# The causal mask moved from the row-max operation of VectorE into the rough-score accumulation of TensorE

### Which function is being tuned?

```python
def _attn(q, k, v, causal):
    scale = 1.0 / math.sqrt(q.shape[-1])
    s = jnp.einsum('bhqd,bhkd->bhqk', q, k) * scale
    if causal:
        mask = jnp.tril(jnp.ones((Tq, Tk), dtype=bool))
        s = jnp.where(mask, s, jnp.finfo(s.dtype).min)
    return jnp.einsum('bhqk,bhkd->bhqd', jax.nn.softmax(s, axis=-1), v)
...
a1 = _attn(q, k1, v1, causal=True)     # 16 heads of 32 + 64
a2 = _attn(q, ks, vs, causal=False)    # 32 selected keys
a3 = _attn(q, kw, vw, causal=True)
out = g[:, 0] * a1 + g[:, 1] * a2 + g[:, 2] * a3
```

### What does the change do?

A bf16 copy of the identity matrix and of the mask's triangular block is made once. Each portion of rough scores gets one more matmul, identity times mask, that is accumulated onto the scores in PSUM: over the two diagonal 128-column blocks of a late bank (256 columns), over the whole 512 columns of an early bank. The matmuls of one bank form one accumulation group. VectorE then takes all maxima of a bank in one plain `tensor_reduce` of 512 columns, six in each step where there were 16 custom operations; the reduce waits on its semaphore directly. The semaphore counts are adapted (7 increments for a step instead of 17).

```diff
@@ -833,7 +833,8 @@
         v1 = [sb(f"v1{i}", [P, NT, HG * VH]) for i in range(G)]
         vw = [sb(f"vw{i}", [P, NT, HG * VH]) for i in range(2)]
         mtok = sb("mtok", [P, NT, P])
-        junk = sb("junk", [P, 16, T], BF16)
+        identb = sb("identb", [P, P], BF16)
+        maskb = sb("maskb", [P, HG, P], BF16)
         prob = [sb(f"prob{i}", [P, HG, 2, TQ]) for i in range(2)]
         prob2 = sb("prob2", [P, T])
         lden = sb("lden", [P, 3, T])
@@ -849,7 +850,7 @@
 
         sel_bank = [x[:, :, :].rearrange("p a c -> p (a c)") for x in (av, dn)]
 
-        names = ("sk_ps sk_used sk_nope sv_done sk_tok skT_ps skt_done mtok_zero rows_set xt_in nt_in nk_in lat_in wl_in kr_in res_in out_done "
+        names = ("sk_ps sk_used sk_nope sv_done sk_tok skT_ps skt_done mtok_zero mask_set rows_set xt_in nt_in nk_in lat_in wl_in kr_in res_in out_done "
                  "pq pkw kn_ps trq_ps trk_ps qn_ps kwn_ps mx_ps mT_ps sc_ps s2_ps av_ps av2_ps op_ps "
                  "rq rk q_copied k_copied q_add k_add kn_copied kr_copied k1b_ready ksb_ready qb_ready kwb_ready qt_ready kt_ready qn_rows kn_rows mrow "
                  "max_op exp_done masked vbd_ready g_ready log2 rec2 log13 rec13 n13 n2 att13 att_ready out_ready gate pgate").split()
@@ -1042,7 +1043,7 @@
                 def rough(b, g, u):
 
                     st = step(b, g)
-                    done = st * 17 + 4
+                    done = st * 7 + 4
                     if u == 0:
                         pe.wait_ge(s["qb_ready"], st + 1)
                         pe.wait_ge(s["ksb_ready"], st + 1)
@@ -1052,14 +1053,16 @@
                         pe.wait_ge(s["kwb_ready"], st + 1)
 
                     def late(i, bank):
-                        nc.tensor.matmul(bank[:, 0:T], qb[:, i, P:T], k1b[:, i, :], start=True, stop=True)
-                        return nc.tensor.matmul(bank[:, T:2 * T], qb[:, i, P:T], kwb[:, i, :], start=True, stop=True)
+                        nc.tensor.matmul(bank[:, 0:T], qb[:, i, P:T], k1b[:, i, :], start=True, stop=False)
+                        nc.tensor.matmul(bank[:, T:2 * T], qb[:, i, P:T], kwb[:, i, :], start=False, stop=False)
+                        diagonal = bank[:, :].rearrange("p (j c) -> p j c", c=T)[:, :, P:T]
+                        return nc.tensor.matmul(diagonal, identb[:, :], maskb[:, 0:2, :], start=False, stop=True)
 
                     def early(i, bank):
                         for j in range(2):
-                            nc.tensor.matmul(bank[:, j * T:j * T + P], qb[:, i + j, 0:P], k1b[:, i + j, 0:P], start=True, stop=True)
-                            last = nc.tensor.matmul(bank[:, j * T + P:j * T + T], qb[:, i + j, 0:P], kwb[:, i + j, 0:P], start=True, stop=True)
-                        return last
+                            nc.tensor.matmul(bank[:, j * T:j * T + P], qb[:, i + j, 0:P], k1b[:, i + j, 0:P], start=(j == 0), stop=False)
+                            nc.tensor.matmul(bank[:, j * T + P:j * T + T], qb[:, i + j, 0:P], kwb[:, i + j, 0:P], start=False, stop=False)
+                        return nc.tensor.matmul(bank[:, :], identb[:, :], maskb[:, :, :].rearrange("p i c -> p (i c)"), start=False, stop=True)
 
                     if u == 0:
                         for t in range(NT):
@@ -1072,21 +1075,21 @@
                         pe.wait_ge(s["max_op"], done + 1)
                         last = early(0, mx[0])
                     if u == 3:
-                        pe.wait_ge(s["max_op"], done + 3)
+                        pe.wait_ge(s["max_op"], done + 2)
                         last = late(1, mx[1])
                     if u == 4:
-                        pe.wait_ge(s["max_op"], done + 7)
+                        pe.wait_ge(s["max_op"], done + 3)
                         last = late(2, mx[0])
                     if u == 5:
-                        pe.wait_ge(s["max_op"], done + 9)
+                        pe.wait_ge(s["max_op"], done + 4)
                         last = early(2, mx[1])
                     if u == 6:
-                        pe.wait_ge(s["max_op"], done + 11)
+                        pe.wait_ge(s["max_op"], done + 5)
                         last = late(3, mx[0])
                     last.then_inc(s["mx_ps"], 1)
 
                 def max_transposes(b, g):
-                    pe.wait_ge(s["max_op"], step(b, g) * 17 + 17 + 4)
+                    pe.wait_ge(s["max_op"], step(b, g) * 7 + 7 + 4)
                     for t in range(NT):
                         last = nc.tensor.transpose(mx[0][:, t * P:(t + 1) * P], mtok[:, t, :], ident)
                     last.then_inc(s["mT_ps"], 1)
@@ -1135,7 +1138,7 @@
                 def weigh_selected(b, g, prep):
                     st, par = step(b, g), g % 2
                     if prep:
-                        pe.wait_ge(s["max_op"], (st + 1) * 17 + 15 + 4)
+                        pe.wait_ge(s["max_op"], (st + 1) * 7 + 6 + 4)
                     pe.wait_ge(s["exp_done"], (st + 2) * EXPS)
                     pe.wait_ge(s["vbd_ready"], st + 1)
                     nc.tensor.matmul(mx[1][:, 0:T], vbd[par][:, :, :].rearrange("p i c -> p (i c)"), prob2[:, :], start=True, stop=True)
@@ -1240,6 +1243,7 @@
                     q_project(0, 1, t)
                 selected("next q")
                 kw_project(0, 1)
+                pe.wait_ge(s["mask_set"], 2)
                 for u in range(7):
                     rough(0, 0, u)
                     if u == 2:
@@ -1456,28 +1460,19 @@
 
                 def maxima(b, g, part):
                     st = step(b, g)
-                    done = [(0, 1, 7, 11)[part]]
-
-                    def row_max(bank, at, width, t, i, branch):
-                        n = done[0] - 1
-                        nc.vector.tensor_tensor_reduce(out=junk[:, n, 0:width], in0=bank[:, at:at + width],
-                                                       in1=cst("mask")[:, T - width:T], scale=1.0, scalar=-3e38, op0=ALU.add, op1=ALU.max,
-                                                       accum_out=mtok[:, t, 32 * i + branch:32 * i + branch + 1]).then_inc(s["max_op"], 1)
-                        done[0] += 1
 
                     def late(u, i, bank):
-                        wait_alone(dve, s["mx_ps"], st * 7 + u + 1, s["gate"])
-                        row_max(bank, 0, T, 1, i, BR1)
-                        row_max(bank, T, T, 1, i, BR3)
+                        dve.wait_ge(s["mx_ps"], st * 7 + u + 1)
+                        nc.vector.tensor_reduce(mtok[:, 1, 32 * i + BR1:32 * i + BR3 + 1], bank[:, :].rearrange("p (j c) -> p j c", c=T),
+                                                X, ALU.max).then_inc(s["max_op"], 1)
 
                     def early(u, i, bank):
-                        wait_alone(dve, s["mx_ps"], st * 7 + u + 1, s["gate"])
-                        for j in range(2):
-                            row_max(bank, j * T, P, 0, i + j, BR1)
-                            row_max(bank, j * T + P, P, 0, i + j, BR3)
+                        dve.wait_ge(s["mx_ps"], st * 7 + u + 1)
+                        nc.vector.tensor_reduce(mtok[:, 0, :].rearrange("p (i c) -> p i c", c=32)[:, i:i + 2, BR1:BR3 + 1],
+                                                bank[:, :].rearrange("p (i j c) -> p i j c", i=2, c=P), X, ALU.max).then_inc(s["max_op"], 1)
 
                     if part == 0:
-                        dve.wait_ge(s["max_op"], st * 17 + 4)
+                        dve.wait_ge(s["max_op"], st * 7 + 4)
                         dve.wait_ge(s["mx_ps"], st * 7 + 1)
                         nc.vector.tensor_reduce(mtok[:, :, :].rearrange("p t (i c) -> p t i c", c=32)[:, :, :, BR2],
                                                 mx[0][:, 0:NT * HG * KEEP].rearrange("p (t i c) -> p t i c", i=HG, c=KEEP), X, ALU.max).then_inc(s["max_op"], 1)
@@ -1579,6 +1574,8 @@
                 selected("start")
                 rotate_q(0, 0)
                 nc.vector.memset(mtok[:, :, :], 0.0).then_inc(s["mtok_zero"], 1)
+                nc.vector.tensor_copy(identb[:, :], ident).then_inc(s["mask_set"], 1)
+                nc.vector.tensor_copy(maskb[:, :, :], cst("mask")[:, P:T].unsqueeze(1).to_broadcast([P, HG, P])).then_inc(s["mask_set"], 1)
                 selected("q")
                 rotate_k(0, 0)
                 selected("k")
```

### Where does the old version spend its time?

The page is one execution under the profiler, slowest core; times in us unless marked ns, Lnnn a source line. Parts: engine busy times, 40 slices in busy tenths (PEclk is TensorE's granted clock), DMA queues, the critical chain, the costliest instruction groups (busy, mean ns, idle before and its releaser), DMA issues.

```text
span 1572.3 us, 42336 instructions
## 1 busy us (share of the span) xinstructions
PE 1480.4 (94%) x13034; PEld 1185.4 (75%) x13034; DVE 1259.7 (80%) x4401; ACT 921.8 (59%) x2313; POOL 603.2 (38%) x1000
## 2 busy tenths in 40 slices
PE   4999999999689999999999999999999999999997
PEld 3888888888467777777777777777777777777775
DVE  5675657666578888988888898988888898888883
ACT  4444434443456666666666676666666666666664
POOL 4100000002335544554445444544455455544543
PEclk9999999999899999999999999999999999999999
DMA  6301111110411000010101001010100001010100
GB/s 176 92 28 44 44 44 30 37 38 1 111 47 29 21 22 27 11 36 3 34 10 29 19 18 34 5 34 3 34 18 21 26 12 36 3 34 7 32 12 5
DMA packets 81518, 49.90 MB, mean 32 GB/s; under 512 B 26960, under 2 KB 74448, under 8 KB 81456
## 3 DMA queue, kind: packets, MB, share of 16 engines
q1 hardware_dynamic: 81456, 49.17, 11.3%
HBM read 30.91 MB, written 17.83 MB: 31 GB/s over the span
## 4 chain that ended last, share of the span: by engine, by line
PE 30%; DVE 23%; ACT 11%; issue 10%; DVEq 1%; SPq 0%; POOL 0%; ACTq 0%; DMA 0%; POOLq 0%
PE av L1132 6%; ACT qt L1305 5%; PE pj L979 5%; DVE junk L1463 5%; DVE qt L1425 5%; DVE kw L1430 5%; PE dn L1132 4%; PE sc L1105 3%; PE mx L1148 2%; DVE qb L1420 2%; ACT vw L1265 2%; PE mx L1091 2%; PE sc L1106 1%; PE mx L1055 1%; ACT rden L1288 1%
## 5 line engine op out<-in xcount | busy, mean ns | idle before, releaser
L1625 POOL TENSOR_SCALAR_AFFINE_SELECT prob<-prob 128x256 f32<-128x256 f32 x512 | 229.6, 472 | 434.8 <-ACT prob L1310 434.8
L1463 DVE CUSTOM_DVE_ANT_0 junk<-mx,const 128x128 bf16<-128x128 f32 (+1 forms) x1024 | 303.4, 353 | 15.8 <-PE mx L1056 15.1
L1310 ACT ACTIVATE prob<-sc 128x384 f32<-128x384 f32 x512 | 235.3, 485 | 104.2 <-PE sc L1106 100.9
L694 PE MATMUL ph<-xhl,w 128*128 128x512 f32 x864 | 226.6, 412 | 8.3 <-DVE hid L524 8.0
L379 ACT ACTIVATE silu<-ph 128x512 f32<-128x512 f32 x144 | 85.3, 597 | 200.1 <-PE ph L694 199.9
L1305 ACT COPY qt<-mx 32x256 f32<-32x256 f32 x256 | 92.8, 362 | 184.5 <-PE mx L1091 179.9
L694 PEld LDWEIGHTS ph<-xhl,w 128*128 128x128 f32 x864 | 161.8, 194 | 46.4 <-DVE hid L524 11.2
L1105 PE MATMUL sc<-qt,k 128*128 128x256 f32 x512 | 164.6, 403 | 16.0 <-ACT prob L1310 14.4
L524 DVE TENSOR_TENSOR hid<-ph,silu 128x512 f32<-128x512 f32 x144 | 97.0, 689 | 86.3 <-ACT silu L379 84.9
L1617 POOL TENSOR_TENSOR tok_k<-rcos_k,rsin_k 128x256 f32<-128x256 f32 x128 | 118.4, 946 | 103.4 <-DVE rsin_k L1406 103.4
L1105 PE MATMUL sc<-qt,kw 128*128 128x256 f32 x512 | 156.7, 388 | 0.0
(11 more groups left out here) (191 smaller groups left out, 3403.6 us busy)
## 6 DMA issues: line engine op xcount, KB each, us to landing
xt_d<-xhl SPq DMA_DIRECT2D x16, 256.0 KB, 2.5
nt_d<-nhl SPq DMA_DIRECT2D x16, 256.0 KB, 2.6
a_nt<-nt_d SPq DMA_DIRECT2D x16, 256.0 KB, 2.7
a_nk<-nt_d SPq DMA_DIRECT2D x16, 256.0 KB, 2.6
a_xt<-xt_d SPq DMA_DIRECT2D x16, 256.0 KB, 2.7
vc<-vs_d SPq DMA_DIRECT2D x256, 4.0 KB, 1.5
ks_d<-s_kt SPq DMA_DIRECT2D x16, 192.0 KB, 2.4
ks<-ks_d SPq DMA_DIRECT2D x64, 48.0 KB, 1.8
```

What stands on the lines that cost most here:

```text
L694: last = nc.tensor.matmul(ph[:, 2 * c + j, :], w[wi], x[xi], start=(n == 0), stop=(n == 2))
L1310: nc.scalar.activation(prob[g % 2][:, i, j, :], sc[:, j, 0:TQ], ACT.Exp, scale=SCALE).then_inc(s["exp_done"], 1)
L1463: nc.vector.tensor_tensor_reduce(out=junk[:, n, 0:width], in0=bank[:, at:at + width], in1=cst("mask")[:, T - width:T], scale=1.0, scalar=- ...
L1625: ins = nc.gpsimd.affine_select(out=at[j], in_=at[j], compare_op=ALU.is_ge, fill=0.0, base=0, pattern=[[0, 2], [1, P]], channel_multiplier=-1)
```

### What were the times without the change?

| what | before |
|---|---|
| time, median of 3 runs (lowest to highest) | 1574.94 us (1572.92 to 1574.96) |
| time of the profiled execution | 1574.02 us |
| its span in the trace | 1572.3 us |
| TensorE matmul busy | 1480.4 us, 94% |
| VectorE busy | 1259.7 us, 80% |
| ScalarE busy | 921.8 us, 59% |
| GpSimd busy | 603.2 us, 38% |
| the 1024 row-max operations (L1463) | 303.4 us, 353 ns each |
| granted TensorE clock, mean of the span | 0.989 of full speed |

### What was expected?

The prediction took the attention loop to be bound by TensorE's path: 0.88 us of masks less 0.45 us of gaps, 0.43 us a step times 64, about 27 us slower, less a little for undercounted gaps: 1600 us, range 1580 to 1614 us.

### What happened to the run time?

Change in run time: +2.3%.

The changed kernel takes 1611.11 us (median of four runs, 1609.1 to 1611.51) against 1574.68 us before (also four runs): 36.4 us more, a ratio of 1.0231 with a 95% interval of 1.0213 to 1.0249. Its profiled execution has a span of 1607.4 us for 1572.3 us.

What follows compares the result with a forecast made beforehand.

Steps and rivals of the forecast that it cites:

- What bounds the stage: Attention loop, 64 steps: TensorE, ScalarE, VectorE, back to TensorE; VectorE's saved time counts only where TensorE waits for a bank.
- the mask matmuls stand on TensorE's path: Between VectorE's casts and the next transposes: four late masks 0.44 us, two early ones 0.44 us, 0.88 us a step added.
- VectorE's saving: Row maxima on VectorE: six 512-column reduces of about 690 ns, 4.1 us a step, replace 16 operations of 5.6 us.
- the size of the gaps: TensorE's waits for row maxima, drains counted out: 0.35 us true gaps plus 0.1 us filled, 0.45 us a step gained.
- the 0.1 us: Gap on TensorE before the first early portion, filled by the mask matmul ahead of it: 0.1 us a step.
- the 0.35 us: Estimated true gaps where TensorE's weight loads wait for row maxima, drains behind running matmuls excluded: 0.35 us a step.
- the table of waits: Profile rows on TensorE's weight loads waiting for the row maxima: 43.5 us in 46 steps, 0.95 us a step.
- The way to the other side: Attention loop: waits all true gaps, masks inside them, transposes 0.35 us a step earlier, 1552 us; faster given 0.11.

### Why the prediction held in its direction and range, and what it undersized

**What bounds the stage: right.** The prediction said that each of the 64 attention steps closes a loop from the transposes of the row maxima through ScalarE and VectorE to the rough scores and then along TensorE to the next transposes, and that VectorE's savings count only where TensorE waits for a bank. The trace of the changed kernel shows the first part of the loop, up to the first rough scores, unmoved (9.29 us before and after in three steps of four, 10.56 us in the fourth) and the second part, TensorE's own, longer by 0.517 us in three steps of four and by 0.777 us in the fourth.

**The main cause: the mask matmuls stand on TensorE's path.** With the bank reduces alone, without the mask matmuls, the kernel took 1564.32 us; with the mask matmuls as well it took 1611.11 us; with each mask matmul issued twice it took 1663.56 us. So the first helping costs 47 us and the second 52 us; the 6 us between them are about what hid in gaps. The prediction had 0.88 us a step for them, from a 256-column matmul at 0.11 us; the second helping measured 0.83 us in the second part of three steps of four and 0.87 us in the fourth. From 700 to 1500 us the granted clock was 1.00, which is the 2.4 GHz level. The Trainium skill, "TensorE: Matmul & The Clock Gate", section "Back-to-back issue gap", gives for a single warm matmul by itself a gap of N / 2.4 + 2.5 ns, which for 256 and 512 columns is an estimate of 109 and 216 ns; this trace agrees, with 0.11 and 0.22 us in the chain. For a stream in which each matmul has its own weight load, the same section of the Trainium skill gives about 131 ns at 512 columns; here, with each mask issued twice, the two 512-column masks of an early portion, each with its own weight load, started 0.22 us apart, and the measurement decides.

**VectorE's saving: one reduce sized right, the saving put too high, and worth next to nothing.** The prediction put a 512-column reduce at about 690 ns, and it took 686 ns. It had six of them, 4.1 us a step, in place of 5.6 us, which is 1.5 us saved. But the 5.6 us add up the durations of operations that overlap. In the kernel before, a 128-column operation of 0.29 us is followed by the next one after 0.21 us:

```profile
912.01 0.29 DVE L1463 CUSTOM_DVE_ANT_0 junk<-mx,const 128x128 bf16<-128x128 f32 x1
...
912.22 0.29 DVE L1463 CUSTOM_DVE_ANT_0 junk<-mx,const 128x128 bf16<-128x128 f32 x1
```

By busy time the 16 operations took 4.8 us a step (137.1 and 84.4 us in 46 steps) and the six reduces 4.05 us (117.9 and 60.4 us in 44 steps), so about 0.76 us was saved, half of what the prediction had; over the whole span VectorE lost 46 us, 0.72 us a step. Even that was worth nothing beside the masks: with the mask matmuls in place and VectorE still doing its 16 old operations, the kernel took 1611.69 us, the same as the changed kernel's 1611.11 us within the intervals, although VectorE was busy for 1260.4 us instead of 1213.5 us. The freed time went into waits: from 700 to 1500 us VectorE waited 54 us for TensorE's masks and 51 us for `rden`, the reciprocals of the softmax sums that ScalarE makes; with the masks and the old operations it was 36.5 and 43 us. The Trainium skill, "Perfetto Trace Analysis", section "Optimizing Scalar/DVE Operations", says that grouping into larger operations can improve throughput if the engine is saturated. The case agrees from the other side: VectorE was busy for 80% and still idle ahead of each loop, and grouping alone was worth 0.65% (1564.32 us).

**The step that missed: the size of the gaps.** The prediction credited 0.45 us a step for gaps on TensorE that would be closed: 0.35 us by the faster row maxima and 0.1 us filled by the first mask. Measured, the reduces alone shorten the second part by 0.171 us in three steps of four and by 0.022 us in the fourth, 0.134 us on average; and of a mask helping of 0.84 us on average 0.716 us showed beside the reduces, so 0.125 us were filled. So the 0.1 us was about right and the 0.35 us was the term that failed. Together the gaps come to 0.26 us instead of 0.45 us, which is 0.19 us x 64 = 12 us. The masks cost 0.84 us instead of 0.88 us, 3 us less over 64 steps. And the prediction went from 1602 us, which its sum gives, down to 1600 us for gaps that it might have undercounted, when it had overcounted them. That accounts for the 11 us by which the result lies above the 1600 us. The result lies only 3 us inside the upper end of the range. The fourth case, the step with the output projection, has nearly no gap to close: there VectorE is ahead and waits for TensorE (before, the reduce of the selected scores waited for its matmuls 11 times in 46 steps, 6.4 us in all). The prediction took one figure for all four steps.

**Why the waits read so large.** The prediction did discount the table of waits, where the weight loads wait 0.95 us a step for the row maxima, but not enough. In a step without the output projection the largest of them is 0.41 us, ahead of the third late portion, and it is no gap. The next largest is 0.37 us, ahead of the second early portion, and less than half of it is one. The timeline of the kernel before:

```profile
912.50 0.64 PE L1113 MATMUL sc<-qt,ks 128*32 128x256 f32 x8
...
913.06 0.10 PEld L1055 LDWEIGHTS mx<-k1b,qb 96*128 96x128 bf16 x1 [0.41 <-DVE mtok L1463]
...
913.51 0.86 PE L1132 MATMUL dn<-prob,const 128*32 128x256 f32 x16
...
914.47 0.10 PEld L1060 LDWEIGHTS mx<-k1b,qb 96*128 96x128 bf16 x1 [0.37 <-DVE mtok L1463]
```

The same places of a step of the changed kernel:

```profile
926.35 0.64 PE L1116 MATMUL sc<-qt,ks 128*32 128x256 f32 x8
...
926.92 0.10 PEld L1056 LDWEIGHTS mx<-k1b,qb 96*128 96x128 bf16 x1 [0.41 <-issue]
...
927.47 0.86 PE L1135 MATMUL dn<-prob,const 128*32 128x256 f32 x16
...
928.26 0.10 PEld L1063 LDWEIGHTS mx<-k1b,qb 96*128 96x128 bf16 x1 [0.20 <-DVE mtok L1466]
```

Ahead of the third late portion (L1055, L1056 after) the weight load is idle for 0.41 us, but the eight matmuls ahead are busy up to it. With the row maxima named as the releaser or not, the portion follows the first of them by the same 0.57 us. Ahead of the second early portion (L1060, L1063 after) the weight load waited until 0.10 us after the 16 matmuls had ended; in the changed kernel it starts before they end, and what is left of the idle time, 0.20 us, is their running-out. The portion moved up by 0.17 us, from 0.96 to 0.79 us behind the first of the 16, which is the 0.171 us that the reduces alone are worth in such a step. These waits add up to 15.4 us in 46 steps, 0.33 us a step, about the 0.35 us that the prediction called true gaps.

**The way to the other side.** The prediction named 1552 us, if the waits were all true gaps, the masks ran inside them and VectorE's shorter work brought the transposes forward. Only a little of each is there: with the reduces alone the kernel reached 1564.32 us, and the masks hid 0.125 us of 0.84 us.

### What carries over to other kernels?

Moving work from an engine with slack to the one that carries the path costs nearly its full length there, even where each piece is a short matmul that looks free beside a long VectorE operation: here 0.84 us of masks a step filled or closed 0.26 us of gaps, and 0.58 us was lost. Before such a trade, sort the waits of the weight loads by whether the matmul ahead is still running; only the rest can be won, and steps of one loop can differ in it. And take an engine's saving from its busy time, since the durations of operations that overlap add up to too much. Splitting a change that moves work between engines into its two halves shows at once which half costs: the reduces alone made the kernel 0.65% faster, the masks alone made it 2.4% slower. The reduces alone leave out the mask on the rough scores, so that their maxima also run over masked keys; they show where the time goes and are no ready replacement.

### What was unexpected about the hardware?

An idle time of the weight loads ahead of a group can be the running-out of the matmuls before it: behind the eight matmuls of the selected scores (L1113 before, L1116 after) it is 0.41 us before and after the change, with no gap in the chain of the changed kernel. Accumulating onto a bank cost no more than writing it: a 256-column mask matmul onto scores held the chain of the changed kernel for 0.11 us, as a 256-column score matmul that only writes did before the change, and a 512-column mask matmul held it for 0.22 us.
